# Routed experts: four result buffers and eight places for homes

## The edit

There are four result buffers instead of two, and eight places for homes instead of four. VectorE's wait before it takes the rows of tile j+1 was for the store of tile j-3; it is now for the store of tile j-5. So the store waited for is six tiles back of the tile whose rows are taken, where it was four. GpSimd's loop and VectorE's loop now have eight tiles to a round, since the places for homes repeat after eight. The semaphores of the stores are four instead of two. SyncE waits for the last stores of all four. The loads, TensorE's and ScalarE's instructions are the same.

```diff
+HOMES = 2 * TILE_SET
...
-        home = [sb(f"home{p}", [P, 1], I32) for p in range(TILE_SET)]
+        home = [sb(f"home{p}", [P, 1], I32) for p in range(HOMES)]
...
-        xs, xsT, ys = ([part(n) for p in range(2)] for n in (ROW, D, D))
+        xs, xsT = ([part(n) for p in range(2)] for n in (ROW, D))
+        ys = [part(D) for p in range(TILE_SET)]
...
-        y_stored = [landed(f"y_stored{l}_", "pool") for l in range(2)]
+        y_stored = [landed(f"y_stored{l}_", "pool", 1, TILE_SET) for l in range(2)]
...
-                    nc.gpsimd.indirect_dma_start(ys_d, bass.IndirectOffsetOnAxis(home[k % TILE_SET][:, 0:1].bitcast(U32), 0),
-                                                 ys[k % 2], None).then_inc(y_stored[l][k % 2].sem, 16)
-
-                sets, left = divmod(RTILES[l] - 1, TILE_SET)
+                    nc.gpsimd.indirect_dma_start(ys_d, bass.IndirectOffsetOnAxis(home[k % HOMES][:, 0:1].bitcast(U32), 0),
+                                                 ys[k % TILE_SET], None).then_inc(y_stored[l][k % TILE_SET].sem, 16)
+
+                rounds, left = divmod(RTILES[l] - 1, HOMES)
                 store(0, 0)
-                with pool.Fori(0, sets) as m:
-                    for k in range(1, 1 + TILE_SET):
-                        store(TILE_SET * m + k, k)
+                with pool.Fori(0, rounds) as m:
+                    for k in range(1, 1 + HOMES):
+                        store(HOMES * m + k, k)
...
-                def tiles(m, count, first=False):
+                def tiles(m, odd, count, first=False):
+
                     es = expert(TILE_SET * m)
                     for k in range(count):
                         j = TILE_SET * m + 1 + k
                         stage(j + 1, k % 2, es[2 + k])
-                        if not (first and k < 2):
-                            dve.wait_ge(y_stored[l][k % 2].sem, y_stored[l][k % 2].reuse(TILE_SET // 2 * m + k // 2))
-                        take_rows(j + 1, k + 2)
-                        take_output(j - 1, k % 2, es[k])
+                        if not first:
+                            dve.wait_ge(y_stored[l][k].sem, y_stored[l][k].reuse(m))
+                        take_rows(j + 1, k, TILE_SET * odd + k + 2)
+                        take_output(j - 1, k % 2, k, es[k])
 
                 sets, left = divmod(RTILES[l] - 1, TILE_SET)
-                tiles(0, TILE_SET, first=True)
-                with dve.Fori(1, sets) as m:
-                    tiles(m, TILE_SET)
-                tiles(sets, left)
+                assert sets % 2
+                tiles(0, 0, TILE_SET, first=True)
+                with dve.Fori(0, sets // 2) as m:
+                    tiles(2 * m + 1, 1, TILE_SET)
+                    tiles(2 * m + 2, 0, TILE_SET)
+                tiles(sets, 1, left)
```

More of the change, by code:

```diff
@@ L513, in load_outputs @@
             def load_outputs(l):
-                for p in range(2):
-                    sp.wait_ge(y_stored[l][p].sem, y_stored[l][p].done((RTILES[l] - 1 - p) // 2))
+                for r in range(TILE_SET):
+                    sp.wait_ge(y_stored[l][r].sem, y_stored[l][r].done((RTILES[l] - 1 - r) // TILE_SET))
                 with sp.Fori(0, BLOCKS // SET) as j:
@@ L688, in store @@
                     pool.sem_inc(waited[1], 1)
-                    nc.gpsimd.indirect_dma_start(ys_d, bass.IndirectOffsetOnAxis(home[k % TILE_SET][:, 0:1].bitcast(U32), 0),
-                                                 ys[k % 2], None).then_inc(y_stored[l][k % 2].sem, 16)
-                sets, left = divmod(RTILES[l] - 1, TILE_SET)
+                    nc.gpsimd.indirect_dma_start(ys_d, bass.IndirectOffsetOnAxis(home[k % HOMES][:, 0:1].bitcast(U32), 0),
+                                                 ys[k % TILE_SET], None).then_inc(y_stored[l][k % TILE_SET].sem, 16)
+                rounds, left = divmod(RTILES[l] - 1, HOMES)
                 store(0, 0)
-                with pool.Fori(0, sets) as m:
-                    for k in range(1, 1 + TILE_SET):
-                        store(TILE_SET * m + k, k)
+                with pool.Fori(0, rounds) as m:
+                    for k in range(1, 1 + HOMES):
+                        store(HOMES * m + k, k)
                 for k in range(1, 1 + left):
-                    store(TILE_SET * sets + k, k)
+                    store(HOMES * rounds + k, k)
             pool.wait_ge(pad_zeroed, 16 * pads)
@@ L1503, in stage, with take_rows, take_output @@
                     nc.vector.tensor_copy(w1_now[p], w1_s[:, bass.ds(e * W1C, W1C)]).then_inc(w1_staged[l].sem, 1)
-                def take_rows(j, k):
+                def take_rows(j, k, n):
                     dve.wait_ge(xs_turned[l].sem, xs_turned[l].done(j))
                     dve.wait_ge(h_made[l].sem, h_made[l].reuse(j))
-                    nc.vector.tensor_copy(home[k % TILE_SET][:, :], xs[k % 2][:, D:ROW].bitcast(I32))
+                    nc.vector.tensor_copy(home[n % HOMES][:, :], xs[k % 2][:, D:ROW].bitcast(I32))
                     nc.vector.tensor_copy(xsT[k % 2], banks[k % 2][:, 0:P]).then_inc(xs_out[l].sem, 1)
-                def take_output(j, p, e):
+                def take_output(j, p, r, e):
                     dve.wait_ge(y_made[l].sem, y_made[l].done(j))
-                    tt(ys[p], banks[4 + p][:, 0:D], b2_s[:, bass.ds(e * D, D)], ALU.add).then_inc(y_ready[l].sem, 1)
+                    tt(ys[r], banks[4 + p][:, 0:D], b2_s[:, bass.ds(e * D, D)], ALU.add).then_inc(y_ready[l].sem, 1)
                 es = expert(0)
@@ L1517, in experts @@
                     stage(j, j, es[j])
-                    take_rows(j, j)
-                def tiles(m, count, first=False):
+                    take_rows(j, j, j)
+                def tiles(m, odd, count, first=False):
                     es = expert(TILE_SET * m)
@@ L1523, in tiles @@
                         stage(j + 1, k % 2, es[2 + k])
-                        if not (first and k < 2):
-                            dve.wait_ge(y_stored[l][k % 2].sem, y_stored[l][k % 2].reuse(TILE_SET // 2 * m + k // 2))
-                        take_rows(j + 1, k + 2)
-                        take_output(j - 1, k % 2, es[k])
+                        if not first:
+                            dve.wait_ge(y_stored[l][k].sem, y_stored[l][k].reuse(m))
+                        take_rows(j + 1, k, TILE_SET * odd + k + 2)
+                        take_output(j - 1, k % 2, k, es[k])
                 sets, left = divmod(RTILES[l] - 1, TILE_SET)
-                tiles(0, TILE_SET, first=True)
-                with dve.Fori(1, sets) as m:
-                    tiles(m, TILE_SET)
-                tiles(sets, left)
-                dve.wait_ge(y_stored[l][0].sem, y_stored[l][0].reuse(RTILES[l] // 2))
-                take_output(RTILES[l] - 1, 0, expert(RTILES[l] - 1)[0])
+                assert sets % 2
[4 more added lines that the diff above has]
+                tiles(sets, 1, left)
+                last = RTILES[l] - 1
+                dve.wait_ge(y_stored[l][last % TILE_SET].sem, y_stored[l][last % TILE_SET].reuse(last // TILE_SET))
+                take_output(last, last % 2, last % TILE_SET, expert(last)[0])
             def combine(l, g):
```

## The program it belongs to

```python
# first layer
routes = jnp.argmax(route_prob, axis=-1)
for e in range(n_experts):
    h = jax.nn.gelu(t @ w1[e] + b1[e])
    y = h @ w2[e] + b2[e]
    out = jnp.where((routes == e)[:, None], y, out)
out = out * route_prob_max[:, None]
...
# second layer
topk_vals, topk_idx = jax.lax.top_k(gates, TOP_K)          # TOP_K = 2
topk_probs = jax.nn.softmax(topk_vals, axis=-1)
w = jnp.sum(topk_probs[:, :, None] * onehot, axis=1)
h = _gelu(jnp.einsum('td,edh->eth', xf, W1) + b1[:, None, :])
y = jnp.einsum('eth,ehd->etd', h, W2) + b2[:, None, :]
moe = jnp.einsum('te,etd->td', w, y)
```

## Where the time went without the edit

| | us |
|---|---|
| median of 3 runs | 1487.05 |
| lowest to highest | 1484.96 to 1490.82 |
| the profiled execution's own time | 1486.48 |
| its span in the profile | 1484.7 |
| PE (TensorE) busy | 1235.5 (83%) |
| DVE (VectorE) busy | 1041.0 (70%) |
| ACT (ScalarE) busy | 863.9 (58%) |
| POOL (GpSimd) busy | 377.3 (25%) |
| POOL L689, 110 indirect stores | 105.0, 0.952 each |
| TensorE busy in 1300 to 1340 us | 36.78 of 40.00, granted clock 1.00 |

### One profiled run, no edit

One profiled execution on the slowest core, in us unless ns is written; L12 is line 12 of the kernel. 1 busy time (PEld: TensorE's weight loads), 2 busy tenths in 40 slices (PEclk: granted clock), 3 DMA queues, 4 the chain that ended last, 5 costly groups with the idle time before them and its releaser, 6 DMA issues.

```text
span 1484.7 us, 30180 instructions
## 1 busy us (share of the span) xinstructions
PE 1235.5 (83%) x9504; PEld 621.7 (42%) x9505; DVE 1041.0 (70%) x1867; ACT 863.9 (58%) x1427; POOL 377.3 (25%) x425
## 2 busy tenths in 40 slices
PE   6289999999999999999971499289997999899881
PEld 3022222222222222233260388145556433788860
DVE  7599999999999999999352144669996400344438
ACT  5068888888888888888860145422226444344443
POOL 5100000000000000000414444066650276244443
PEclk9579999999999999999995699589998999999996
DMA  5200000000000000014373122500000011122233
GB/s 177 101 23 23 23 19 14 15 23 23 23 23 23 23 18 13 17 29 163 94 127 69 47 60 56 190 1 0 1 0 1 16 49 54 41 59 58 57 92 114
DMA packets 54968, 72.68 MB, mean 49 GB/s; under 512 B 8556, under 2 KB 42604, under 8 KB 54360
## 3 DMA queue, kind: packets, MB, share of 16 engines
q1 hardware_dynamic: 45544, 50.12, 10.6%
q0 software_dynamic: 8464, 20.96, 5.6%
q10 hardware_dynamic: 864, 0.26, 0.1%
HBM read 41.66 MB, written 29.34 MB: 48 GB/s over the span
## 4 chain that ended last, share of the span: by engine, by line
PE 51%; ACT 15%; issue 11%; DVE 7%; DMA 6%; POOL 6%; SPq 1%; ACTq 1%; DVEq 1%; POOLq 0%
PE sums L798 14%; ACT xa L1127 11%; PE pair L768 7%; PE pair L821 7%; DMA routed_outputs<-arena,home 4%; PE pair L951 4%; PE pair L1006 4%; PE pair L1040 3%; PE pair L1032 3%; PE pair L962 3%; POOL arena L713 3%; POOL sorted_rows L681 2%; DVE arena L1311 2%; ACT o_rows L1081 1%; PE turn L782 1%
## 5 line engine op out<-in xcount | busy, mean ns | idle before, releaser
L1311 DVE TENSOR_REDUCE arena<-pair 128x2 f32<-128x1024 f32 x512 | 610.4, 1221 | 47.4 <-PE pair L768 34.3
L1127 ACT ACTIVATE xa<-pair 128x1024 f32<-128x1024 f32 x512 | 519.3, 1021 | 110.4 <-PE pair L821 101.9
L798 PE MATMUL sums<-xa,arena 128*32 128x256 f32 x4096 | 327.7, 392 | 11.8 <-ACT o_rows L1081 9.4
L768 PE MATMUL pair<-arena 48*128 48x512 bf16 x1024 | 203.3, 395 | 45.8 <-DMA arena<-split_parts 19.8
L1198 ACT ACTIVATE arena<-pair,arena 128x128 f32<-128x128 f32 x440 | 125.4, 368 | 186.1 <-PE pair L951 186.1
L821 PE MATMUL pair<-arena 50*128 50x512 bf16 x1024 | 200.5, 388 | 2.2 <-DVE arena L1311 1.7
L951 PE MATMUL pair<-arena 128*128 128x128 f32 x880 | 127.7, 290 | 25.2 <-DVE arena L1509 19.3
L689 POOL DMA_INDIRECT routed_outputs<-arena,home x110 | 105.0, 954 | 171.3 <-DVE arena L1513 168.0
L798 PEld LDWEIGHTS sums<-xa,arena 128*32 128x32 f32 x4096 | 80.9, 108 | 155.3 <-issue 145.5
L611 POOL CAST arena<-arena 128x16 bf16<-128x16 f32 x32 | 6.3, 197 | 510.0 <-DVE arena L1319 510.0
L821 PEld LDWEIGHTS pair<-arena 50*128 50x128 bf16 x1024 | 49.1, 92 | 197.9 <-issue 115.5
(11 more groups left out here) (210 smaller groups left out, 1317.2 us busy)
## 6 DMA issues: line engine op xcount, KB each, us to landing
arena<-sorted_rows SPq DMA_DIRECT2D x112, 64.5 KB
sorted_rows<-xb POOLq DMA_DIRECT2D x4, 1548.0 KB, 16.0
arena<-split_parts SPq DMA_DIRECT2D x64, 96.0 KB
arena<-routed_outputs SPq DMA_DIRECT2D x24, 256.0 KB, 2.9
w_s<-in_w SPq DMA_DIRECT2D x2, 2064.0 KB, 7.9
arena<-split_parts SPq DMA_DIRECT2D x64, 64.0 KB
w_s<-in_w SPq DMA_DIRECT2D x2, 2048.0 KB, 12.5
split_parts<-xa SPq DMA_DIRECT2D x8, 384.0 KB, 3.8
```

What stands on the lines that cost most here:

```text
L768: last = mm(pairs[pair][:, u, :], q_rows[r][at, t, m * P:(m + 1) * P], k_rows[r][at, t, half * BLOCK:(half + 1) * BLOCK], start=True, stop ...
L798: last = mm(sums_bank[VPAD * h:VPAD * (h + 1), cols], v_quad[r][:, kt, h, :], probs[:, (2 * a + t) % 4, u, cols], start=kt == 0 and part = ...
L1127: nc.scalar.activation(probs[:, (2 * a + t) % 4, :, :].rearrange("p u n -> p (u n)"), pairs[score_pair(first, 2 * a + t)][:, :, :].rearran ...
L1311: nc.vector.tensor_reduce(half_max[r][:, m, 2 * t:2 * t + 2, half:half + 1], pairs[pair][:, :, :], AX.X, ALU.max, negate=True)\
```

## Measured

The edit saved 1.1% of the run time.

The changed kernel took 1471.15 us (median, 1470.11 to 1472.27), the kernel before 1487.44 us (1484.96 to 1490.82). The ratio is 0.9889, with a 95% interval of 0.9868 to 0.9911: 16.3 us less. 1465 us had been forecast, in a range of 1459 to 1472 us.

The account below looks back on a forecast made before the run. TensorE sets the routed stages' pace at 1.90 us a tile, stopped once a set by VectorE's store wait. Removing 27 x 0.87 = 23.5 us gives 1463.6 us; a third of a 4.6 us load loss makes 1465 us, range 1459 to 1472 us.

Parts of the forecast that it names:

- VectorE's stop for the store: Routed stages, copy of rows and homes: the wait, 1.1 us at longest, should vanish with the store six tiles back.
- the stretched period: Routed stages, once per four tiles: TensorE's turn comes after 2.77 instead of 1.90 us; removing this gains 0.87 us a set.
- The sum of 23.5 us: Both routed stages, 110 tiles: 27 sets each gain 0.87 us, which gives 1463.6 us.
- the two slower tiles of a set: Routed stages: two tiles of each set, 4.41 us together, read the experts' numbers and stay as they are.
- a third of 4.6 us: Row loads with two buffers: a set needing 8.38 instead of 8.21 us loses 4.6 us; a third was taken, giving 1465 us.
- The load of 3.40 us: One measured load of rows; started 0.79 us after the turn, it makes two tiles need at least 4.19 us.
- longer stores and loads: Closer transfers lengthen each other: with 4.0 us loads a set takes 9.58 us, the kernel 1500.5 us; slower with 0.02.

## Afterwards

### Why the prediction was right, and where its sum was off

- That VectorE's stop for the store would vanish: right, and it is the main cause of the outcome. VectorE's wait for the store of four tiles back stretched one tile of each set, and asking only for the store of six tiles back took that away. The changed kernel took 1471.15 us against 1487.44 us, and with the old wait put in again, all buffers and loops kept, it took 1490.04 us. No stop for a store is left in the trace.
- That the gain is the stretched period, 2.77 - 1.90 = 0.87 us in each of 27 sets, and not VectorE's whole idle time: right for that tile, which takes 1.90 us now. The sum of 23.5 us was nevertheless too large as a gain, since what this tile gave up came back in part elsewhere.
- That the two slower tiles of a set, 4.41 us, "read the experts' numbers and stay": this is the step that failed. They take 2.70 + 1.90 = 4.60 us. The set takes 8.39 us and not 8.21 us, and 27 x 0.18 = 4.9 us of the gain went there. The tile after the read grew from 2.43 or 2.39 to 2.70 us, and the one behind it shrank from about 2.0 to 1.90 us. TensorE's stop for rows and its sequencer's read of numbers had overlapped: in the stopped tile the gelu was done early, so the read came 0.35 us after the start of the second-matrix multiplication and not 0.6 us after it. With the reads, and VectorE's choice of the matrix by them, left out of both kernels the change was worth 26.9 us (1475.38 to 1448.51), with it 16.3 us. With TensorE's read moved behind the first multiplication and turn of a set, the changed kernel took 1464.02 us, 7.1 us less, so the place of the read matters.
- Not foreseen: in six sets VectorE's start of a round of eight tiles makes a tile of 2.19 instead of 1.90 us, 1.7 us in all. At these six the staging copy takes 0.59 to 0.66 us where it takes 0.43 us at the other six starts of a round, and each slow copy starts 0.52 to 0.60 us after the start of one of GpSimd's store instructions. With the old wait put back the rounds of eight tiles are the same, and no staging copy takes over 0.5 us. So a longer loop alone doesn't explain the slow copy, and meeting the store instruction is the better account; no run kept the two apart on purpose.
- That the loads of rows take back a third of 4.6 us: wrong, though it moved the forecast the right way, and that was luck. Without reads, tiles followed at 1.90 us with the same two buffers, and a load had at most 3.14 us. The load of 3.40 us that this rested on was a real one at the end of a stage. The profile puts 0.28 us of idle time of TensorE down to it, and the turn came 1.25 us after the start of the multiplication ahead of it, where 0.99 us is usual behind a stop. But no load in the steady part took as long.
- That longer stores and loads could make the kernel slower, at 1500.5 us: did not happen; no turn in the steady part waited for a load.
- The range of 1459 to 1472 us held by 0.9 us at its upper end. The gain was 16.3 us where 22 us had been forecast, and what was missing came from two terms that had been put at nothing, the reads that come back and the slow starts of a round. So the direction and the cause were foreseen, and the size only because the range was wide enough.

What stays open is how the 22.6 us of the reads divide. The moved read shows 7.1 us for the place of TensorE's; VectorE's, its loop's round and the stages' heads were not taken one by one.

### What to carry to other kernels

A stop that recurs once in a set of tiles is a loop, here addition, store, copy, multiplications, addition: 6.54 us for three tiles against 5.7 us of work, measured without the reads. Lengthening the distance removes it at the price of a few small buffers. But price the gain against the other stops of the same set: what had hidden behind the removed one comes back, here about 0.2 us of 0.87 us in each set. A read of a number from memory by a sequencer is best placed where that sequencer would wait for another engine anyway.

### What the runs showed of the hardware that was not expected

- A read of one number on TensorE's sequencer takes 302 ns, but the next multiplication started only 1.0 us after the read's start, since arithmetic, a check and waits stand around the read.
- The releaser that the profile named for TensorE's stops ahead of the first multiplication, ScalarE's gelu (13.5 us, 25 times), was only a neighbour in time: with the read moved none was put down to it, and ScalarE's work had not changed.
- A stop costs TensorE about 0.25 us more than the idle time that the profile shows: tiles with 0.62, 0.54 and 0.27 us of idle time took 2.77, 2.70 and 2.43 us, which is 0.87, 0.80 and 0.53 us over 1.90 us. A part of it is that the eight matmul records of one multiplication take 1.15 to 1.16 us behind a stop and 1.06 us behind other work, at a granted clock of 1.00.
- VectorE's staging copy took 0.59 to 0.67 us, and not 0.43 to 0.49 us, in 12 of the 666 copies of the six traces: in all that started 0.52 to 0.60 us after the start of one of GpSimd's store instructions (0.95 us long), and in no other.
